# Quantised attention in pairs of heads: 8-bit integer stores for the rounding, heads read in quadrants of TensorE's rows, and a new order of work on VectorE

### Which function is being tuned?

```python
def quantize(x, width=8, frac=4):
    scale = float(2 ** frac)
    q = jnp.clip(jnp.round(x * scale), -128, 127) / scale
    return x + jax.lax.stop_gradient(q - x)
xq = quantize(x)
q = jnp.einsum('bnc,oc->bno', xq, quantize(Wq)).reshape(B, N, H, D).transpose(0, 2, 1, 3)
kv = jnp.einsum('bnc,oc->bno', xq, quantize(Wkv)).reshape(B, N, 2, H, D)
k, v = ...                                   # H = 16 heads of D = 8
attn = jnp.einsum('bhnd,bhmd->bhnm', quantize(q), quantize(k))
attn = jax.nn.softmax(quantize(attn * sm_scale), axis=-1)
attn = quantize(attn)
z = jnp.einsum('bhnm,bhmd->bhnd', quantize(attn), quantize(v))
out = jnp.einsum('bnc,oc->bno', quantize(z), quantize(Wproj)) + bproj
```

### Which lines change?

The step of stage D becomes a pair of heads, 64 steps in a round. The weights of the queries and keys are laid out so that each head's 8 channels begin a quadrant of 32 rows, four heads to a tile; a head's scores are a product over its own 32 rows, the queries are no longer masked, and four query and four key products per slot take the place of one each. Rounding and clipping become a store into an 8-bit integer tile: a pair's scores (128x1024, two PSUM banks) are rounded by VectorE in three steps of four, by ScalarE in the fourth. The exponential, the scaling and the transposes keep their sizes, two per step; one copy of 128x1024 takes the transposed probabilities of a pair from PSUM. In each step VectorE rounds first (pair i), then takes the reciprocals (pair i-1), then copies the transposes (pair i-3). The output projection becomes a piece (P0 to P3) of the eighth bank, and the buffers hold two pairs. The diff, cut to its core:

```diff
-ROUND_V = 3
+ACT_ROUNDS = 4
...
-_place("C", 18, "D", 0, "Q")
-_place("C", 19, "D", 0, "K")
-_place("C", 20, "D", 0, "V")
+for _n in range(NG):
+    _place("C", 18 + 2 * _n, "D", 0, f"Q{_n}")
+    _place("C", 19 + 2 * _n, "D", 0, f"K{_n}")
+_place("C", 25, "D", 0, "V")
 _place("C", 26, "C", 1, "Y")
...
-for _n, _p in enumerate("TQKV"):
-    _place("D", 30 + 3 * _n, "D", 1, _p)
-_place("D", 26, "D", 1, "xq")
-
-for _i, _p in ((93, "T"), (94, "scores"), (96, "exp"), (98, "probs"), (101, "turn"), (102, "out")):
+for _n, _p in enumerate(("T", "Q0", "K0", "Q1", "K1", "Q2", "K2", "Q3", "K3", "V")):
+    _place("D", 10 + 2 * _n, "D", 1, _p)
+_place("D", 9, "D", 1, "xq")
+for _g in range(SLOTS * T):
+    _place("D", 8 * _g + 14, "D", _g // T, f"P{_g % T}")
...
-        Qmd = sb("Qmd", [P, 4, P], BF16)
-        dsum = sb("dsum", [P, 4])
-        drin = sb("drin", [P, 4])
-        zh = sb("zh", [P, P], F16)
-        zq = sb("zq", [P, 2, P], BF16)
+        dsum = sb("dsum", [P, 2, 2])
+        drin = sb("drin", [P, 2, 2])
+        z8 = sb("z8", [P, P], I8)
+        zq = sb("zq", [P, P], BF16)
...
-        QTd = at([P, SLOTS, S], BF16)
-        KTd = at([P, SLOTS, S], BF16)
+        QD = at([P, SLOTS, NG, S], BF16)
+        KD = at([P, SLOTS, NG, S], BF16)
         Vq = at([P, SLOTS, T, D], BF16)
-        y16 = at([P, 3, S], F16)
-        Ed = at([P, 3, S], F32)
-        Pb = at([P, 3, S], BF16)
-        PTd = at([P, 3, S], BF16)
+        y8 = at([P, 3, 2, S], I8)
+
+        at = carver(shared_acf)
+        Ed = at([P, 4, S], F32)
+        Pb = at([P, 4, S], BF16)
+        PTd = carver(masked_v[:, T * VSTRIDE - FC:])([P, 2, 2 * S], BF16)
...
+        def rounded(u):
+
+            by_act = (u + ACT_ROUNDS - 1) // ACT_ROUNDS
+            return (rs["d_ya"], by_act + 1) if u % ACT_ROUNDS == 0 else (rs["d_yv"], u + 1 - (by_act if u else 0))
...
+                        elif stage == "D" and name[0] in "QK":
+                            o = (int(name[1]) + NG * (name[0] == "K")) * P
+                            last = mm(b7[:], wD[:, o:o + P], xqT[:], start=True, stop=True)
+                        elif stage == "D" and name[0] == "P":
+                            last = mm(b7[:, 0:P], zq[:], wD[:, 2 * NG * P + D:], start=True, stop=True)
...
-                        if i < 2 * UNITS:
-                            s = i // UNITS
-
-                            pe.wait_ge(rs["d_qmv"] if i % 2 else rs["d_qm"], i // 2 + 1)
-                            if i % UNITS == 0:
-                                pe.wait_ge(rs["dq_ready"], 3 * s + 2)
-                            if i >= 3:
-                                pe.wait_ge(*rounded(i - 3))
-                            mm(score[i % 3][:], Qmd[:, i % 4, :], KTd[:, s, :], start=True,
-                               stop=True).then_inc(rs["d_s"], 1)
-                        j = i - 6
-                        if 0 <= j < 2 * UNITS:
-                            pe.wait_ge(rs["d_p4"], j + 1)
+                        if i < ND:
+                            s, t, p = i // (T * PAIRS), i // PAIRS % T, i % PAIRS
+                            if i % (T * PAIRS) < PAIRS and p % 2 == 0:
+                                pe.wait_ge(rs["dq_ready"], DQ[s, f"K{p // 2}"])
+                            if i >= 2:
+                                pe.wait_ge(*rounded(i - 2))
+                            for h in range(2):
+                                last = mm(bank[2 * (i % 2) + h][:], QD[rows(p, h), s, p // 2, t * P:t * P + P],
+                                          KD[rows(p, h), s, p // 2, :], start=True, stop=True)
+                            last.then_inc(rs["d_s"], 1)
+                        j = i - 3
+                        if 0 <= j < ND:
+                            pe.wait_ge(rs["d_p4"], 2 * j + 2)
                             if j >= 2:
                                 pe.wait_ge(rs["d_ptc"], j - 1)
-                            for k in range(T):
-                                last = tr(bf_bank(2 + j % 2)[:, k * P:k * P + P], Pb[:, j % 3, k * P:k * P + P], ident_b)
+                            for h in range(2):
+                                for k in range(T):
+                                    o = h * S + k * P
+                                    last = tr(bf_bank(4 + j % 2)[:, o:o + P], Pb[:, 2 * (j % 2) + h, k * P:k * P + P],
+                                              ident_b)
                             last.then_inc(rs["d_pT"], 1)
-                        j = i - 8
-                        if 0 <= j < 2 * UNITS:
-                            s, h, g = j // UNITS, j % H, j // H
-                            if j % UNITS == 0:
+                        j = i - 4
+                        if 0 <= j < ND:
+                            s, p, g = j // (T * PAIRS), j % PAIRS, j // PAIRS
+                            if j % (T * PAIRS) == 0:
                                 pe.wait_ge(rs["d_vm"], s + 1)
-                            if h == 0:
-                                if g >= 2:
-                                    pe.wait_ge(rs["d_xadd"], g - 1)
+                            if p == 0:
+                                if g:
+                                    pe.wait_ge(rs["d_z8"], g)
 
                                 for k in range(T):
-                                    mm(bank[4 + g % 2][:, 0:P], Vq[:, s, k, :], neg8[:], start=(k == 0), stop=False)
+                                    mm(bank[6][:, 0:P], Vq[:, s, k, :], neg8[:], start=(k == 0), stop=False)
                             pe.wait_ge(rs["d_ptc"], j + 1)
-                            for k in range(T):
-                                last = mm(bank[4 + g % 2][:, 0:P], Vmd[:, k, h * P:h * P + P],
-                                          PTd[:, j % 3, k * P:k * P + P], start=False,
-                                          stop=(h == H - 1 and k == T - 1))
+                            for h in range(2):
+                                for k in range(T):
+                                    o = (2 * p + h) * P
+                                    last = mm(bank[6][:, 0:P], Vmd[:, k, o:o + P],
+                                              PTd[:, j % 2, h * S + k * P:h * S + k * P + P], start=False,
+                                              stop=(p == PAIRS - 1 and h == 1 and k == T - 1))
                             last.then_inc(rs["d_pv"], 1)
...
+                        elif stage == "D" and name[0] in "QKV":
                             act.wait_ge(full, n + 1)
-                            k = 3 * s + "QKV".index(name)
-                            if k:
-                                act.wait_ge(rs["dq_ready"], k)
-                            av(ph[:], b7[:], ACT.Copy, bias=MAGIC, scale=1.0 / GRID).then_inc(free, 1)
+                            if DQ[s, name] > 1:
+                                act.wait_ge(rs["dq_ready"], DQ[s, name] - 1)
+                            av(ph[:], b7[:], ACT.Copy, scale=1.0 / GRID).then_inc(free, 1)
...
-                        if i < 2 * UNITS and (i + 1) % ROUND_V:
+                        if i < ND and i % ACT_ROUNDS == 0:
                             act.wait_ge(rs["d_s"], i + 1)
                             if i >= 3:
-                                act.wait_ge(rs["d_exp"], i - 2)
-                            av(y16[:, i % 3, :], score[i % 3][:], ACT.Copy, bias=MAGIC,
-                               scale=DSCALE).then_inc(rs["d_y16"], 1)
-                        j = i - 2
-                        if 0 <= j < 2 * UNITS:
-                            act.wait_ge(rs["d_clip"], j + 1)
-                            if j >= 3:
-                                act.wait_ge(rs["d_p4"], j - 2)
-                            av(Ed[:, j % 3, :], y16[:, j % 3, :], ACT.Exp, bias=-MAGIC / GRID, scale=1.0 / GRID,
-                               accum_out=dsum[:, j % 4:j % 4 + 1]).then_inc(rs["d_exp"], 1)
+                                act.wait_ge(rs["d_exp"], 2 * i - 4)
+                            av(y8[:, i % 3], score2[i % 2], ACT.Copy, scale=DSCALE).then_inc(rs["d_ya"], 1)
+                        j = i - 1
+                        if 0 <= j < ND:
+                            act.wait_ge(*rounded(j))
+                            for h in range(2):
+                                if j >= 2:
+                                    act.wait_ge(rs["d_p4"], 2 * j - 3 + h)
+                                av(Ed[:, 2 * (j % 2) + h, :], y8[:, j % 3, h, :], ACT.Exp, scale=1.0 / GRID,
+                                   accum_out=dsum[:, j % 2, h:h + 1]).then_inc(rs["d_exp"], 1)
...
+                            dst = Vq[:, s].rearrange("p t d -> p (t d)") if name == "V" else \
+                                (QD if name[0] == "Q" else KD)[:, s, int(name[1]), :]
+                            v.tensor_copy(dst, ph[:]).then_inc(rs["dq_ready"], 1)
+                            dve.wait_ge(rs["dq_ready"], DQ[s, name])
+                        elif stage == "D" and name[0] == "P":
```

(173 more changed lines are left out.)

73 lines of the change are left out of this document (11 added, 62 removed).

### Where does the old version spend its time?

The page is one execution under the profiler, slowest core; times in us unless marked ns, Lnnn a source line. Parts: engine busy times, 40 slices in busy tenths (PEclk is TensorE's granted clock), DMA queues, the critical chain, the costliest instruction groups (busy, mean ns, idle before and its releaser), DMA issues.

```text
span 1592.8 us, 24448 instructions
## 1 busy us (share of the span) xinstructions
PE 1320.8 (83%) x7332; PEld 850.3 (53%) x7414; DVE 1052.8 (66%) x2935; ACT 827.8 (52%) x1670; POOL 626.2 (39%) x1103
## 2 busy tenths in 40 slices
PE   4888899898776687999848888998986766779997
PEld 1333567643444465777624445776434444557775
DVE  4556444456898866888745553444569978678886
ACT  1344344434887654666414442344358977555664
POOL 3123121102787634544421231212037876435443
PEclk8567899999999787999956678999989997979999
DMA  6000000000000010111000000000000000101110
GB/s 253 1 1 1 1 1 0 1 0 1 2 2 2 1 50 18 41 47 49 22 22 1 1 1 0 1 1 1 0 1 2 2 1 8 47 14 51 43 42 28
DMA packets 16786, 30.23 MB, mean 19 GB/s; under 512 B 1465, under 2 KB 7047, under 8 KB 16263
## 3 DMA queue, kind: packets, MB, share of 16 engines
q1 hardware_dynamic: 16647, 28.57, 5.6%
HBM read 27.52 MB, written 1.05 MB: 18 GB/s over the span
## 4 chain that ended last, share of the span: by engine, by line
PE 32%; POOL 6%; DVE 5%; issue 4%; ACT 3%; POOLq 0%; DVEq 0%; ACTq 0%
POOL shared_bd L1585 3%; PE low_banks L913 2%; PE bank L754 2%; PE low_banks L915 2%; PE low_banks L914 2%; PE low_banks L771 2%; PE low_banks L780 2%; PE bank L628 2%; PE low_banks L901 1%; PE low_banks L829 1%; PE low_banks L903 1%; PE low_banks L902 1%; PE low_banks L722 1%; PE bank L838 1%; PE low_banks L825 1%
## 5 line engine op out<-in xcount | busy, mean ns | idle before, releaser
L1613 POOL TENSOR_SCALAR hidden_r<-shared_bd 128x512 fp32r<-128x512 f32 x256 | 188.2, 736 | 225.1 <-ACT shared_bd L1110 199.0
L1473 DVE TENSOR_TENSOR hidden_r<-shared_bd,hidden_r 128x512 fp32r<-128x512 f32 x256 | 188.0, 748 | 59.3 <-POOL hidden_r L1613 59.2
L1585 POOL TENSOR_SCALAR shared_bd<-shared_bd,drin 128x512 bf16<-128x512 f32 x256 | 194.8, 761 | 71.0 <-DVE drin L1419 53.0
L861 PE MATMUL low_banks<-cb,shared_bd 128*128 128x128 bf16 x1024 | 111.3, 237 | 98.0 <-POOL shared_bd L1585 54.9
L1096 ACT ACTIVATE shared_bd<-shared_bd 128x512 f32<-128x512 f16 x256 | 159.6, 625 | 53.0 <-DVE shared_bd L1431 28.2
L1110 ACT ACTIVATE shared_bd<-low_banks,small 128x512 f32<-128x512 f32 x172 | 118.3, 689 | 118.4 <-DVE hidden_r L1473 83.2
L1334 DVE CUSTOM_DVE_ANT_0 low_banks<-low_banks,cb 128x128 f32<-128x128 f32 (+3 forms) x256 | 119.2, 517 | 58.3 <-PE low_banks L722 58.0
L861 PEld LDWEIGHTS low_banks<-cb,shared_bd 128*128 128x128 bf16 x1024 | 68.0, 104 | 165.5 <-POOL shared_bd L1585 127.9
L913 PE MATMUL low_banks<-hidden_r,weights_r 128*128 128x512 f32 x256 | 110.2, 430 | 15.3 <-DVE hidden_r L1473 14.4
L1413 DVE COPY shared_bd<-low_banks 128x512 bf16<-128x512 bf16 x256 | 105.4, 412 | 20.6 <-PE low_banks L861 19.4
L1089 ACT ACTIVATE shared_bd<-low_banks 128x512 f16<-128x512 f32 x172 | 102.3, 596 | 19.1 <-PE low_banks L853 6.0
(11 more groups left out here) (260 smaller groups left out, 3301.0 us busy)
## 6 DMA issues: line engine op xcount, KB each, us to landing
w1F<-in_f_w SPq DMA_DIRECT2D x32, 256.0 KB, 2.7
w2F<-in_f_w SPq DMA_DIRECT2D x32, 256.0 KB, 2.7
wBk<-in_b_wk SPq DMA_DIRECT2D x1, 1536.0 KB, 12.1
cb<-in_const_b SPq DMA_DIRECT2D x1, 1024.0 KB, 6.0
wBq<-in_b_wq SPq DMA_DIRECT2D x1, 1024.0 KB, 8.8
out<-shared_acf SPq DMA_DIRECT2D x4, 256.0 KB, 2.4
X<-in_x SPq DMA_DIRECT2D x4, 256.0 KB, 2.9
small<-in_w_small SPq DMA_DIRECT2D x1, 709.0 KB
```

What stands on the lines that cost most here:

```text
L861: last = tr(bf_bank(2 + j % 2)[:, k * P:k * P + P], Pb[:, j % 3, k * P:k * P + P], ident_b)
L1473: v.tensor_tensor(hl[:, j % 3, :], hid1[:, j % 2, :], hh[:, j % 3, :], ALU.subtract) \
L1585: g.tensor_scalar(Pb[:, j % 3, :], Ed[:, j % 3, :], drin[:, j % 4:j % 4 + 1], 8.0, ALU.mult, ALU.add).then_inc(rs["d_p4"], 1)
L1613: g.tensor_scalar(hh[:, i % 3, :], hid1[:, i % 2, :], 1.0, 1.0, ALU.mult, ALU.mult).then_inc(rs["f_hi"], 1)
```

### What were the times without the change?

| | |
|---|---|
| time, median of 3 runs | 1597.74 us (1590.57 to 1603.36) |
| the profiled execution: its own time, its span | 1594.41 us, 1592.8 us |
| TensorE busy, granted clock | 1320.8 us (83%), 0.885 |
| VectorE, ScalarE, GpSimd busy | 1052.8 (66%), 827.8 (52%), 626.2 us (39%) |
| memory traffic | 30.23 MB, 19 GB/s on average |

### What was predicted before the run?

VectorE was taken to bound stage D, with ScalarE and GpSimd close behind. About 38 us won on 128 pairs, against about 10 us for added products, gave 28 us less: 1570 us, range 1528 to 1604.

### Faster or slower?

The edit cost 0.58% of the run time.

The changed kernel takes 1604.28 us, the median of 18 runs (1598.09 to 1611.91), beside 1594.9 us for the kernel before on the same chips: a ratio of 1.0058, 95% interval 1.0040 to 1.0076. It is 0.6% slower. The profiled execution spans 1605.9 us.

A forecast was written before the change was run, and what follows sets the result against it.

The forecast's parts named there:

- the engines' work falls: Stage D: the change lightens every engine but TensorE; GpSimd loses its mask, ScalarE rounds less.
- 2.24 us for two units: Stage D before: VectorE's two copies, two clips, two thirds of a rounding and a mask, with overlap.
- the 1.75 us for the kernel after: Stage D: VectorE's estimated time per pair: three quarters of a doubled rounding, one doubled copy and the reciprocals.
- a pair takes 1.9 to 2.0 us: Stage D: expected time per pair after the change, instead of 2.15 us, with fourth-step waits and output rows included.
- the output rows of each query tile: Stage D: a cost counted, without its own size, within the expected 1.9 to 2.0 us a pair.
- the 1 us of the fourth step: Stage D: ScalarE rounds before its exponentials; VectorE, at its reciprocals, waits about 1 us for them each time.
- The strongest way to the other side: Stage D: two-pair buffers cause mutual waits, TensorE's clock sinks; pair about 2.4 us, kernel near 1630; slower given 0.12.
- The twelve added products of a round: Stage C and early D: six more query and key products per slot, with evacuations, cost about 10 us.
- The 0.3 us a pair: Stage D: expected gain on each of 128 pairs, about 38 us in all.

### Why was the prediction wrong?

The forecast was 1570 us, 28 us less; the change made the kernel 0.6% slower (1604.28 us beside 1594.9).

The main cause: at the border between two query tiles TensorE waits for VectorE to copy the finished tile out of the only output bank, and that copy stands last in a step in which VectorE itself waits for ScalarE. TensorE stood for 21.0 us in seven borders of one round. With that copy alone put at the head of its step the kernel took 1574.04 us on a chip where the kernel before took 1591.64 us, and the stage of the quantised attention fell from 181.8 to 169.0 us in each of the two rounds; before the change it took 182.5 and 182.2 us. So the order of VectorE's work at the borders took 12.8 us a round, 26 us in all, nearly the gain that was forecast.

Point by point:

- That the engines' work falls was right. VectorE's part of a pair was estimated at 0.9 us of rounding and 0.7 us of copying; a rounding of 128x1024 took 1.216 us in three steps of four, and a copy 0.675 us. Its sum for the kernel before, 2.24 us for two units, leaves out VectorE's two reciprocals (0.15 us each), while the 1.75 us for the kernel after has them in; the work fell by more than these two sums say.
- That a pair takes 1.9 to 2.0 us was right only where neither a border nor the pieces of the following sublayers fall. In the kernel after, two of ScalarE's roundings, one in four steps, began at 490.92 and 498.86 us: 7.94 us for four pairs, 1.98 us a pair, the wait of VectorE in the fourth step included; three more such intervals took 7.68 to 8.30 us. Over the whole stage of 64 pairs a pair took 2.84 us (2.85 before the change), and with the output copy at the head of its step 2.64 us.
- The step that failed is the term for "the output rows of each query tile". It got no size of its own: the 1.75 us of VectorE's work and a quarter of the 1 us of the fourth step already make the 2.0 us a pair that include it. The prediction left out who waits for the copy of these rows: the kernel before had two output banks and never waited for one at a border, while the new scores take four banks, the transposes two and the pieces one, which leaves one for the output. With a single buffer the place of its release in the releasing engine's order is part of the path.
- Why the release was so late: a tile has eight pairs and ScalarE rounds in every fourth, so each border falls into a step in which ScalarE rounds for 1.02 us before its two exponentials. VectorE, at its reciprocals, waits there for the exponentials (1.18 us at the border at 484 us of the trace), copies the transposes (0.69 us), and then the output. TensorE stood for 2.77 us, and VectorE's next rounding then waited 1.60 us for late scores. So one late release cost time on both sides.
- The strongest way to the other side was seen as a falling clock, brought on by buffers of two pairs, with a pair at 2.4 us and 1630 us. The clock did fall, from 0.89 over the stage before the change to 0.79, but it was the smaller part of the loss. With 16 products put in front of each border's wait, so that TensorE hardly stood, the clock of the stage rose to 0.85; the stage took 177.1 us, 4.7 us a round less, and the kernel 1595.47 us, about 5 us less than the 1600.9 us that the changed kernel would take on that chip by its ratio to the kernel before. With the copy moved and a clock of 0.84 the stage took 169.0 us. So some 5 of the 12.8 us a round came back with the clock, and the rest is, by this comparison, the waiting. The granted clock was 1.00 in the 4 us that hold a standstill of 2.77 us, and 0.57 in the 4 us behind it. The lower of the array's two levels, 1.2 of 2.4 GHz, shows there: two score products took 0.60 us instead of 0.39. The Trainium skill, "TensorE: Matmul & The Clock Gate", Part 1, "What's actually happening", says that the array's clock is gated by how busy the engine has been; the trace agrees, with the fall to 0.57 behind the standstill.
- The twelve added products of a round were priced at about 10 us in all. The first slot's six alone took about that: the stretch from the stage before to the first scores, in which they lie, grew from 68.4 to 73.2 us a round, 9.6 us in both. The second slot's six lie inside the attention stage, and no run shows their cost apart. With five of the first slot's nine query, key and value products moved behind the first scores, the stretch fell to 69.0 us and the attention stage rose from 181.8 to 186.2 us, so their place did not matter.

What stays open: with the copy moved, the kernel is 17.6 us faster than before, and 28 were forecast. TensorE still waits 9.1 us a round at the borders, 4.9 of them at one border, where VectorE is busy with the pieces of a following sublayer ahead of the copy. The 0.3 us a pair were also taken on all 128 pairs, and came on part of them: by the starts of ScalarE's exponentials the first 40 pairs of round 1 took 97.7 us before, 98.7 after and 86.0 with the copy moved, 0.29 us a pair less than before; the last 24, among which the pieces of the following sublayers lie, took 77.2, 74.4 and 73.9 us, 0.14 us a pair less. Whether it would serve as well to move ScalarE's rounding to another step of a tile was not tried. A second output bank, which might take that wait away, was not tried: all eight banks are in use. Two tiles in two halves of the one bank were not tried either. The Trainium skill, "PSUM — Partial Sum Buffer", "PSUM bank collisions raise a hardware error", says that TensorE may not write a bank in the rows that VectorE reads at that time, even at other columns; no run here shows that.

### What carries over to other kernels?

When a change spends PSUM banks on wider steps and a buffer goes from two to one, look for the instruction that frees it and put it at the head of its engine's step, before that engine can wait for anything else; here that one move was worth 1.6%. Here lighter engines alone gained nothing while one of them, once a tile, waited in the order of the program with another engine's release behind it. And when a sum says that every engine's work falls, read the borders of the outer loop by themselves: in this kernel the inner step did what was forecast between the borders, in the first five of a round's eight tiles, and seven borders a round took it back.

### What did the runs show of the hardware?

- A product over 32 rows with 512 columns from each of two quadrants took 0.39 us for the two at full clock, into two banks, where one product over 128 rows with 512 columns had taken 0.38 us before. By the starts in the trace, the second product of a pair began 3 to 6 ns behind the first, and the next product over 128 rows at the earliest 0.32 us behind the pair's start, where it had been 0.22 us behind a single product before. So the second head's scores cost about 0.1 us more, and not 0.22. At the start of a round the four products of two pairs, in four quadrants, began within 0.01 us. The Trainium skill, "TensorEngine Tiling (Array Packing)", "Key Properties", says that different tiles of the array can work in parallel; the trace agrees, with the two starts 3 to 6 ns apart.
- Rounding by a store into an 8-bit integer tile took somewhat less than twice the time for twice the elements: 1.216 us for 128x1024 on VectorE, where 128x512 into a 16-bit float had taken 0.680 us, and 1.02 us on ScalarE, where 0.596 us had been spent on half as much. The kernel after has no instruction for the clipping there.
- A stage's length repeated to 0.3 us between the two rounds of a trace for B, C and D in all six kernels, while stage A, with its own code the same in all, took from 161.0 to 169.7 us. So a difference of some us between two executions says little until it is read by stage.
